# The last 64 channels of a shared expert as a half unit, and another split of its units

**Profile.** How to read it: one execution, slowest core, us unless ns; L and a number is a source line. 1 busy time by engine, 2 the same in 40 slices (tenths; PEclk the granted TensorE clock), 3 DMA queues, 4 the chain that set the end, 5 groups by cost and what they waited for, 6 DMA issues and landing times.

```text
span 1616.6 us, 26880 instructions
## 1 busy us (share of the span) xinstructions
PE 1524.2 (94%) x8420; PEld 831.4 (51%) x8421; DVE 837.4 (52%) x1579; ACT 584.9 (36%) x879; POOL 411.7 (25%) x446
## 2 busy tenths in 40 slices
PE   4788998999999999998999999899799999999999
PEld 2333443444444444443466666566466666666544
DVE  6677777884443457566344444343344344444344
ACT  3665555643322343331133333233233333333211
POOL 0000000000000005546234444444344444444200
PEclk9899999999999999999999999999999999999999
DMA  4234444447754544101555646777844744444423
GB/s 141 83 118 148 167 168 146 151 166 286 250 205 135 184 168 152 61 28 36 188 134 88 146 84 146 202 206 199 264 84 80 207 87 80 85 83 84 60 76 125
DMA packets 85333, 222.38 MB, mean 138 GB/s; under 512 B 11940, under 2 KB 13476, under 8 KB 84248
## 3 DMA queue, kind: packets, MB, share of 16 engines
q1 hardware_dynamic: 57176, 162.73, 29.3%
q0 software_dynamic: 28096, 58.84, 20.1%
HBM read 140.95 MB, written 80.58 MB: 137 GB/s over the span
## 4 chain that ended last, share of the span: by engine, by line
PE 70%; DVE 14%; DMA 8%; ACT 5%; issue 2%; POOLq 1%; POOL 0%; SPq 0%; ACTq 0%; DVEq 0%
PE ring L731 21%; PE ring L641 19%; PE downs L652 14%; PE downs L750 11%; DMA sums_at<-rows,pair_now 7%; PE ring L720 2%; DVE tmp L1090 2%; PE ring L740 2%; DVE moe L1045 2%; DVE weights L1045 1%; DVE acc L1363 1%; DVE rows L1071 1%; DVE h L1099 1%; PE ring L670 1%; ACT weights L877 1%
## 5 line engine op out<-in xcount | busy, mean ns | idle before, releaser
L641 PE MATMUL ring<-xt,weights 128*128 128x512 f16 x2048 | 472.3, 383 | 20.2 <-DVE h L1099 12.8
L731 PE MATMUL ring<-weights,moe 128*128 x2664 | 417.1, 313 | 1.9 <-POOLq L596 1.1
L652 PE MATMUL downs<-weights,hidden 128*128 128x512 f16 x1408 | 333.6, 386 | 27.3 <-DVE acc L1363 18.5
L641 PEld LDWEIGHTS ring<-xt,weights 128*128 128x128 f16 x2048 | 200.4, 99 | 263.3 <-DVE h L1099 14.7
L731 PEld LDWEIGHTS ring<-weights,moe 128*128 128x128 f16 x2664 | 260.4, 98 | 132.2 <-issue 4.4
L565 POOL DMA_INDIRECT place_at<-pair_i,table_i x96 | 95.5, 995 | 673.8 <-DVE table_i L1202 645.8
L750 PE MATMUL downs<-weights,moe 128*128 x999 | 235.1, 381 | 14.7 <-DVE moe L1288 14.7
L652 PEld LDWEIGHTS downs<-weights,hidden 128*128 128x128 f16 x1408 | 138.5, 99 | 201.4 <-issue 30.8
L606 POOL DMA_INDIRECT sums_at<-rows,pair_now x111 | 177.3, 1597 | 147.4 <-ACT rows L914 103.8
L1288 DVE TENSOR_TENSOR moe<-ring,moe 128x384 f16<-128x384 f32 x111 | 61.9, 558 | 245.8 <-ACT moe L907 245.8
L750 PEld LDWEIGHTS downs<-weights,moe 128*128 128x128 f16 x999 | 97.9, 98 | 109.4 <-issue 17.1
(11 more groups left out here) (172 smaller groups left out, 1176.3 us busy)
## 6 DMA issues: line engine op xcount, KB each, us to landing
staged<-w_moe SPq DMA_DIRECT2D x64, 544.0 KB, 4.7
e_split<-moe SPq DMA_DIRECT2D x64, 544.0 KB, 3.4
weights<-e_split SPq DMA_DIRECT2D x16, 1408.0 KB, 7.4
weights<-e_split SPq DMA_DIRECT2D x16, 768.0 KB, 6.7
rows<-x SPq DMA_DIRECT2D x8, 1024.0 KB, 5.9
staged<-w_mlp SPq DMA_DIRECT2D x8, 1024.0 KB, 9.5
staged<-w_mix SPq DMA_DIRECT2D x8, 768.0 KB, 6.1
staged<-b_moe SPq DMA_DIRECT2D x16, 352.0 KB, 8.7
```

Of the source, the lines that this page charges most:

```text
L641: mm = pe.matmul(ring[:, 2 * slot + m, :], w_of(pw, w0, P), rows_t(px, k), start=(k == 0 and n == 0), stop=(k == KD - 1 and n == 2))
L652: mm = pe.matmul(downs[:, t, :], hidden[:, hslot, ph, c, t * P:(t + 1) * P], w_of(pw, UP + c * D, D), start=(first and c == 0 and n == 0), ...
L731: mm = pe.matmul(ring[:, m, 0:HE], xs[:, i % 2, px, k * P:(k + 1) * P], expert(j, (2 * k + m) * HE, HE, pw), start=(k == 0 and n == 0), st ...
```

**Old kernel.**

| what | before |
|---|---|
| time, median of 3 runs | 1616.78 us (1615.99 to 1618.36) |
| time of the profiled execution, and its span | 1618.33 us, 1616.6 us |
| TensorE products busy | 1524.2 us, 94% of the span, 8420 instructions |
| VectorE busy | 837.4 us, 52% |
| ScalarE busy | 584.9 us, 36% |
| GpSimd busy | 411.7 us, 25% |
| shares of the chain that ended last | PE 70%, DVE 14%, DMA 8%, ACT 5% |

**Reference program.**

```python
HS = 2 * 352                       # 704 channels of the shared expert
...
y, _ = jax.lax.scan(expert_step, y0, (w1, b1, w2, b2, w3, b3, cw.T))
z = jax.nn.silu(xf @ ws1.T + bs1) * (xf @ ws3.T + bs3) @ ws2.T + bs2
return (y + z).reshape(shape)
```

**Modification.** The 704 channels become 5 full units and one half unit of 64 channels. Ahead of the slots a block now has 3 full units and the half unit (4 units in the list), in the tail 2 full units. The half unit lays 64 gate columns and 64 up columns side by side, so that one up series of 12 products makes both. Its hidden rows hold the high part in partitions 0 to 63 and the low part in 64 to 127; its down series has two products for each tile of 128 tokens, the second over 64 partitions, and the bias product behind them. An addition of the slots' sums comes at each unit of the tail from the fifth on, instead of every second one. The tail's weights lie together in one place.

```diff
-SHARED_UNITS = (3, 3)
+SHARED_UNITS = (4, 2)
+HALF = P // 2
...
-    for j, u in enumerate((51, 54, 57)):
+    for j, u in enumerate((51, 54, 57, 60)):
         after[u].append(("split", 16 + j))
...
     for n in range(ahead + 2, len(units)):
         tail += down(n - 2) + [("U", n, None)]
-        if n >= ahead + 4 and n % 2 == 0:
-            tail.append(("S", (n - ahead - 4) // 2))
+        if n >= ahead + 4:
+            tail.append(("S", n - ahead - 4))
...
+            def up_half(slot, w_of, rows_t):
+
+                for k in range(KD):
+                    for n, (pw, px) in enumerate(PASSES):
+                        mm = pe.matmul(ring[:, 2 * slot, :], w_of(pw, k * P, P), rows_t(px, k),
+                                       start=(k == 0 and n == 0), stop=(k == KD - 1 and n == 2))
+                mm.then_inc(filled, 2)
+
+            def down_half(hslot, w_of, b):
+
+                for t in range(NT):
+                    rows_h = hidden[:, hslot, 0, 0, t * P:(t + 1) * P]
+                    pe.matmul(downs[:, t, :], rows_h, w_of(0, HALF_UP, D), start=False, stop=False)
+                    pe.matmul(downs[:, t, :], rows_h[0:HALF], w_of(1, HALF_UP, D)[0:HALF], start=False, stop=False)
+                    pe.matmul(downs[:, t, :], cwt(b)[:, t * P:(t + 1) * P], ob16[:], start=False, stop=True
+                              ).then_inc(tile_done, 1)
...
+            def half_unit(fill, slot, silu_slot, bias, read, hslot, done):
+
+                act.wait_ge(filled, fill)
+                act.activation(sil[HALF:P, silu_slot, :], ring[0:HALF, 2 * slot, :], ACT.Silu, scale=1 / WS,
+                               bias=bias).then_inc(silu_ready, 1)
+                act.wait_ge(freed, read)
+                act.wait_ge(tile_done, done)
+                act.activation(hidden[0:HALF, hslot, 0, 0, :], tmp[0:HALF, silu_slot, :], ACT.Copy,
+                               scale=1 / WS).then_inc(h_high, 1)
...
+            def half_unit(fill, slot, silu_at, silu_slot, bias, hslot, high):
+
+                dve.wait_ge(filled, fill)
+                dve.wait_ge(silu_ready, silu_at)
+                dve.scalar_tensor_tensor(out=tmp[0:HALF, silu_slot, :], in0=ring[HALF:P, 2 * slot, :],
+                                         scalar=bias, in1=sil[HALF:P, silu_slot, :], op0=ALU.add, op1=ALU.mult
+                                         ).then_inc(freed, 1)
+                dve.wait_ge(h_high, high)
+                dve.scalar_tensor_tensor(out=hidden[HALF:P, hslot, 0, 0, :], in0=tmp[0:HALF, silu_slot, :],
+                                         scalar=1 / WS, in1=hidden[0:HALF, hslot, 0, 0, :], op0=ALU.mult,
+                                         op1=ALU.subtract).then_inc(h_ready, 1)
```

More of the change, by code:

```diff
@@ L36 @@
 COLS = {MIX: UP + D, MLP: UP + 2 * D, SHARED: UP + D}
+HALF_UP = KD * P
+HALF_COLS = HALF_UP + D
 WCOLS = 4 * COLS[MLP]
@@ L249, in layer @@
         ebias = spare[:, 0:EBUFS * 2 * HE].rearrange("p (j n) -> p j n", j=EBUFS)
-        last_low = spare[:, EBUFS * 2 * HE:EBUFS * 2 * HE + COLS[SHARED]].bitcast(F16)
         piece = moe[:].rearrange("p (i a n) -> p i a n", i=2, a=2)
@@ L340, in cwt @@
         def cwt(b):
-            c0 = SHARED_UNITS[0] * COLS[SHARED] + b * TB
+            c0 = (SHARED_UNITS[0] - 1) * COLS[SHARED] + HALF_COLS + b * TB
             return weights[0:BIAS_ROWS, 0, 0, c0:c0 + TB]
         def split_cols(w):
+            if w + 1 == N_STAGED:
+                return HALF_COLS
             if w < N_STAGED:
@@ L376, in unit_weights, with halved @@
             if (ph, g) == (SHARED, 1):
[L377 to L380, removed]
+                return lambda pw, a, n: flat[:, c0 + 2 * pw * COLS[SHARED] + a:c0 + 2 * pw * COLS[SHARED] + a + n]
             buf = 0 if ph == SHARED else g
             return lambda pw, a, n: weights[:, buf, pw, c0 + a:c0 + a + n]
+        def halved(u):
+            return units[u][:2] == (SHARED, 0) and units[u][4]
         def expert(j, a, n, pw):
@@ L479, in load_shared @@
                 n = COLS[SHARED]
[L480 to L484, removed]
+                for pw in range(2):
+                    sp.dma_start(flat[:, 2 * pw * n:2 * (pw + 1) * n].rearrange("p (c n) -> p c n", c=2),
+                                 s_split[:, :, pw, :].rearrange("c p n -> p c n")).then_inc(shared_loaded, 16)
             load_x(0)
@@ L643, in up, with down @@
                     mm.then_inc(filled, 1)
-            def down(hslot, chunks, w_of, first, last, read, bias_of=None):
+            def down(hslot, chunks, w_of, first, last, read):
                 for t in range(NT):
@@ L653, in down @@
                                            w_of(pw, UP + c * D, D), start=(first and c == 0 and n == 0),
[L654 to L657, removed]
+                                           stop=(last and c == chunks - 1 and n == 2))
                     mm.then_inc(tile_done, 1)
+            def up_half(slot, w_of, rows_t):
[11 more added lines that the diff above has]
+                              ).then_inc(tile_done, 1)
             def slot_for(item):
@@ L685, in up_unit @@
                     elif c == 0:
-                        pe.wait_ge(shared_loaded, 16 * 3)
+                        pe.wait_ge(shared_loaded, 16 * 2)
+                if halved(u):
+                    up_half(s, unit_weights(u), lambda px, k: xt[:, b, px, k, :])
+                    return
                 up(s, unit_weights(u), lambda px, k: xt[:, b, px, k, :])
@@ L698, in down_unit @@
                     pe.wait_ge(h_ready, gated(u) + 1)
-                biased = last and (ph, g) == (SHARED, 0)
-                if biased:
+                if halved(u):
                     pe.wait_ge(freed, item_of[("P", b)] + 1)
+                    down_half(u % HSLOTS, unit_weights(u), b)
+                    return
                 down(u % HSLOTS, 1 + (ph == MLP), unit_weights(u), c == 0, last,
-                     sums_read(run_of[u]) if run_of[u] else None, bias_of=b if biased else None)
+                     sums_read(run_of[u]) if run_of[u] else None)
             slot_buffer = [pe.alloc_register(f"slot_buffer{i}") for i in range(2)]
@@ L980, in walk @@
                                 split_high(step[2])
+                        elif halved(u):
+                            half_unit(2 * item + 2, s, gated(u) % 2, ubias[0:HALF, SHARED_UNITS[0] * g + c, 0:1],
+                                      item + 1, u % HSLOTS, tiles(u - HSLOTS + 1))
                         else:
@@ L1351, in walk @@
                                 split_low(step[2])
+                        elif halved(u):
+                            half_unit(2 * item + 2, s, gated(u) - N_MIX + 1, gated(u) % 2,
+                                      ubias[HALF:P, SHARED_UNITS[0] * g + c, 1:2], u % HSLOTS, u + 1)
                         else:
@@ L1438, in layouts, with shared_units @@
                       for c in range(8)])
[L1440 to L1448, removed]
+    def shared_units(u1, u3, u2, c1, c3):
+        whole = [np.concatenate([up(u1, r), up(u3, r), u2[r:r + P], c1[r:r + P, None], c3[r:r + P, None]], 1)
+                 for r in range(0, u1.shape[0] - HALF, P)]
+        r = u1.shape[0] - HALF
+        both = np.concatenate([u1[r:], u3[r:]], 0)
+        half = np.concatenate([up(both, 0), np.concatenate([u2[r:], u2[r:]], 0),
+                               np.zeros((P, COLS[SHARED] - HALF_COLS), both.dtype)]
+                              + [np.concatenate([c1[r:], c3[r:]], 0)[:, None]] * 2, 1)
+        return np.stack(whole[:SHARED_UNITS[0] - 1] + [half] + whole[SHARED_UNITS[0] - 1:])
+    w_shared = shared_units(a["L0_ffn_ws1"], a["L0_ffn_ws3"], a["L0_ffn_ws2"].T, a["L0_ffn_bs1"], a["L0_ffn_bs3"])
     def expert_rows(u1, u3, u2):
```

**Predicted.** TensorE was taken to bound the kernel at both places changed. Products -13.8 us, filled idle time -2.9 and a later end +1.1 summed to -15.6 us, from 1616.8 to 1601.2 us, range 1598.0 to 1604.5.

**Outcome.** Run time went down by 0.57%.

| | before | after |
|---|---|---|
| median | 1617.4 us (1615.99 to 1618.36, 4 runs) | 1608.14 us (1606.59 to 1609.64, 4 runs) |
| ratio | | 0.9943, 95% interval 0.9926 to 0.9961 |
| profiled execution, span | 1618.33 us, 1616.6 us | 1608.91 us, 1607.2 us |
| TensorE busy, instructions | 1524.2 us, 8420 | 1515.8 us, 8356 |

64 products are gone, as the diff says, and the kernel is 9.3 us faster; the forecast was 15.6 us.

The account below looks back on a forecast made before the run.

Parts of the forecast that it names:

- The tail loses 31.1 us of products: In the tail, four of the twelve units go, at 7.77 us of TensorE products each: 31.1 us less.
- 80 more products ahead at 0.216 us each: Ahead of the slots, four half units of 12 up and 8 down products add 17.3 us.
- About 2.9 us of idle time ahead are filled: Ahead, at the wait behind the slot table: of 8.06 us idle, 5.2 us are left, 2.9 us won.
- The slow products behind the idle time stay as they were: Ahead, behind the idle time: 12 products that took 4.72 us instead of 2.59 should stay slow.
- The last evacuation is 1.1 us later: At the end, the last addition of slot sums (2.29 us) delays the last evacuation by 1.1 us.
- The forecast's rival: Ahead, the half unit's chain stalls TensorE at each block, 8.06 + 2.13 us each; two give 1621.6 us; slower 0.03.

Follow-up runs that it names:

- the second trace of the changed kernel: The changed kernel run once more, unedited, on one chip beside the kernel before and the variants: 1609.25 us, ratio 0.9939 to the kernel before.

**Why the prediction was half right, and what the missing time was.**

The main cause of the outcome: 64 fewer products on a TensorE that sets the path, 64 x 0.216 = 13.8 us, of which the half unit's own down series took back 3.4 us, because a product over 64 partitions stands between products over 128 and over 96. With that one product run over all 128 partitions, and nothing else changed, the twelve products took 2.59 us instead of 3.44, and the kernel 1603.7 us instead of 1609.3 beside it. Of these 5.6 us the four down series are 3.4. In its trace the slots were also 1.6 us shorter and the stretch ahead began 0.9 us later, and the edit touches neither. So its time lies inside the forecast range of 1598.0 to 1604.5, but how far inside is luck.

Point by point:

- *The tail loses 31.1 us of products.* Right: a unit still takes 7.77 us, and there are four fewer.
- *80 more products ahead at 0.216 us each.* This is the step that failed. The price came from series whose products all cover 128 partitions. In the half down series the distances from start to start were 0.32, 0.32 and 0.22 us, so twelve took 3.44 us instead of 2.59; four blocks make 3.4 us. At each change of the partition count to 64 and from 64 the weight load of 0.1 us started only with its own product, not a product early. With the same twelve products grouped by kind (two changes instead of eight) the series took 2.80 us and the kernel 1605.1 us. The diff showed the `[0:HALF]`; the forecast gave a half product a whole product's price, and the price was higher. The Trainium skill, page "TensorEngine Tiling (Array Packing)", section Key Properties, says that changing the tiling mode drains TensorE. The traces agree with that at 0.1 us a change, if 64 partitions are such a mode here, which no run shows by itself.
- *About 2.9 us of idle time ahead are filled, because the slot table is reached about 3 us earlier and the first block's evacuation comes before it.* Right in size: the wait behind the slot table fell from 8.06 to 5.06 us, and the table began 3.15 us earlier. The reason was right in part: the first block's evacuation stood before the table in the old order too (717.08 against 744.40). What changed is the work behind which the table stands, and that TensorE then waited for the half unit's hidden rows instead of the second block's evacuation. With the half unit alone, units not moved, almost all of the 5.2 us saved in the first two blocks went into longer waits for VectorE (3.4) and slow products behind one of them (1.7), and the kernel took 1611.9 us against 1609.3 with the move.
- *The slow products behind the idle time stay as they were.* Wrong in size. The forecast priced them at 2.13 us, 4.72 less 2.59; but 4.72 is read from the timeline, where a down series at 2.4 GHz takes 2.75 us, so it was 1.97. In the first trace of the changed kernel the 84 products from the idle time (755.53) to the next half up series (778.26) took 22.73 us. At 0.216 us each they are 18.13, the changes of partition count add 0.86, and 3.7 us are left: 1.8 us more than before. TensorE worked about 8.4 us at 1.2 GHz there, and 4 before.
- *The last evacuation is 1.1 us later.* Right: the tail is 30.02 us shorter, not 31.08, and the last addition of slot sums stands on the chain with 2.21 us.
- *The slots.* The forecast had no term for them, and the change leaves their program as it was. They took 1.64 us longer in the first trace (721.72 against 720.08 us).

The gap of 6.2 us between the forecast 15.6 and the 9.4 of the two traces is then 3.4 (changes of partition count) + 1.8 (lower clock) + 1.6 (slots), less 0.6 for an earlier start of the stretch and 0.1 for the wait; about 0.1 us stays unassigned. The first part is shown by two experiments. The other two are only measured. The forecast's rival, a half unit whose chain through ScalarE and VectorE stalls TensorE at every block, did not occur: only one half down series waited (5.06 us, for the half unit's hidden rows), the one behind the slot table, where the forecast had counted 5.2.

What stays open. The slots took 721.72 and 721.75 us in the two traces of the changed kernel, 720.08 before, and 719.78 to 720.12 in the three variants, with the same slot program; among them are two that have the moved units as well, so the move alone does not explain it. Stretches of the slots, before and in the two traces of the changed kernel (us, busy us of PE, PEld, DVE, ACT, POOL with counts, granted clock, DMA share, GB/s):

```profile
797.84:1517.92 720.08, 702.55 (x4429) 449.99 (x4428) 301.53 (x555) 236.13 (x441) 305.24 (x325) 1.00 0.59 133
816.82:1538.54 721.72, 702.98 (x4429) 449.99 (x4428) 301.62 (x555) 236.33 (x441) 305.81 (x325) 0.99 0.58 131
818.12:1539.87 721.75, 704.79 (x4429) 450.39 (x4428) 301.62 (x555) 236.20 (x441) 305.70 (x325) 0.99 0.58 131
```

TensorE's idle time, the first number less its busy time, is 17.5, 18.7 and 17.0 us. So the same 1.6 us are mostly longer waits in one trace (1.2) and only busier, slower products in the other (2.2 busy, 0.6 less idle). That speaks for chance rather than for a fixed cost of the change, but it does not settle it; the kernel before alone ranged over 6.2 us in eleven runs.

The longer stretch at 1.2 GHz came in the three traces in which products over 64 partitions followed the idle time (about 8.4 to 9.9 us of work at that level), and not in the variant with 128 partitions (about 6), nor before (4), nor with the units not moved (2.7). Grouping the products left it (9.0 us). Part of the spread is when the clock fell: it was at 0.50 from 754.6 us on before, 2.8 us ahead of TensorE's first product, and from 755.8 on in the second trace of the changed kernel, 0.3 us ahead. From fall to rise the stretch is about 10.2 us in the three traces with 64 partitions and 6.8 in the other three. But six executions do not prove that these products are the reason, and the idle times in front of them differ.

**What to carry to other kernels.**

Halving a unit pays only at the price of the products that are left: look at the distance from start to start of a product of the new shape, and keep the partition count of neighbours the same. Where the spare partitions can hold something that may be added, as here the low rows against a copy of the low weights, a full product is cheaper than the exact half; where not, group the products by partition count. And work taken from an engine that waits for another can go into the wait: with the half unit alone, 10.4 us less work ahead of the slots (64 x 0.216 less 3.4) let them begin only 6.2 us earlier (791.67 against 797.84).

**What the runs showed of the hardware.**

- For f16 products of 128x512, a change from 128 partitions to 64 and one from 64 to 96 cost 0.1 us each (0.32 us instead of 0.22 from start to start). A change between 128 and 96 cost nothing (0.22), and four products over 64 partitions in a row took 0.97 us, one change and no more. The configurations that the Trainium skill lists under Tiling Modes in "TensorEngine Tiling (Array Packing)" have 128, 64 or 32 rows; by these rows 96 partitions behave as 128.
- After an idle time of 5 to 9 us the granted clock was at 0.50 when TensorE resumed in all six traces, but the work done before it rose again ranged from about 2.7 to 9.9 us. It had fallen to 0.50 between 0.3 and 4.1 us before TensorE resumed.
